# Scores of the first query tile: two of three split-precision passes as one matmul over both halves of the keys

**Trace summary.** How to read it: one execution, slowest core, us unless ns; L and a number is a source line. 1 busy time by engine, 2 the same in 40 slices (tenths; PEclk the granted TensorE clock), 3 DMA queues, 4 the chain that set the end, 5 groups by cost and what they waited for, 6 DMA issues and landing times.

```text
span 1562.9 us, 25667 instructions
## 1 busy us (share of the span) xinstructions
PE 1526.4 (98%) x8368; PEld 1327.8 (85%) x8368; DVE 1314.5 (84%) x2815; ACT 1131.0 (72%) x2517; POOL 964.7 (62%) x1210
## 2 busy tenths in 40 slices
PE   7999999999999999999999999999999999999996
PEld 6778888888888888888888888888888877888885
DVE  6888888888888888888888888888888877888876
ACT  5777787778777777777777777777777866555552
POOL 2667666766676667666766676667566744544454
PEclk9999999999999999999999999999999999999999
DMA  8444555546554645465546545554656541111100
GB/s 289 86 85 88 89 115 90 98 83 118 101 89 89 115 88 88 89 116 91 99 83 124 92 88 102 102 89 88 117 101 129 102 125 41 42 52 43 41 15 27
DMA packets 458613, 144.81 MB, mean 93 GB/s; under 512 B 435440, under 2 KB 449776, under 8 KB 458480
## 3 DMA queue, kind: packets, MB, share of 16 engines
q1 hardware_dynamic: 458480, 143.18, 47.4%
HBM read 25.70 MB, written 8.39 MB: 22 GB/s over the span
## 4 chain that ended last, share of the span: by engine, by line
PE 58%; DVE 19%; ACT 13%; issue 6%; DMA 3%; POOL 0%; DVEq 0%; SPq 0%; ACTq 0%
PE ring L791 28%; PE ring L865 9%; PE ring L1388 9%; PE out_ps L879 6%; ACT probs L512 5%; PE out_ps L1405 5%; DVE probs L700 4%; DVE pT_lo L687 4%; ACT half_hi L476 2%; DMA turned_hi<-half_hi 2%; DVE kT_lo L673 2%; ACT kT_hi L458 2%; ACT zT_hi L458 2%; DVE v_lo L673 1%; DVE probs L706 1%
## 5 line engine op out<-in xcount | busy, mean ns | idle before, releaser
L421 POOL TENSOR_TENSOR half_lo<-probs,half_hi 128x512 f16<-128x512 f32 (+3 forms) x512 | 508.1, 1023 | 19.3 <-DMA turned_lo<-half_lo 16.1
L415 POOL TENSOR_SCALAR probs<-probs,row_inv 128x512 f32<-128x512 f32 (+3 forms) x512 | 265.0, 537 | 405.5 <-DVE row_inv L709 405.5
L512 ACT ACTIVATE probs<-probs,neg_max 128x512 f32<-128x512 f32 (+3 forms) x512 | 284.7, 556 | 272.6 <-DVE neg_max L706 272.1
L706 DVE CUSTOM_DVE_ANT_0 probs<-probs,key_rel 128x512 f32<-128x512 f32 (+3 forms) x512 | 265.7, 537 | 56.6 <-DVE probs L700 2.0
L700 DVE TENSOR_SCALAR probs<-ring 128x512 f32<-128x512 f32 (+1 forms) x384 | 227.2, 592 | 2.4 <-POOL half_lo L421 1.4
L476 ACT CAST half_hi<-probs 128x512 f16<-128x512 f32 (+3 forms) x512 | 207.7, 457 | 3.1 <-DMA turned_hi<-half_hi 2.3
L482 ACT ACTIVATE pT_hi<-turned_hi 128x1664 fp32r<-128x1664 f16 x128 | 204.4, 1597 | 0.0
L1061 POOL TENSOR_TENSOR kept_lo<-hid,kept_hi 128x512 fp32r<-128x512 f32 x64 | 106.0, 1684 | 146.1 <-ACT kept_hi L1125 146.1
L687 DVE TENSOR_SCALAR pT_lo<-turned_lo 128x1664 fp32r<-128x1664 f16 x128 | 177.2, 1384 | 1.9 <-DMA turned_lo<-half_lo 1.8
L791 PE MATMUL ring<-kT_hi,qT_hi 128*128 128x512 f32 (+3 forms) x512 | 168.1, 328 | 7.4 <-DVE kT_lo L673 7.4
L865 PE MATMUL ring<-pT_lo,v_hi 128*128 128x512 f32 (+3 forms) x512 | 165.6, 323 | 0.0
(11 more groups left out here) (154 smaller groups left out, 4051.8 us busy)
## 6 DMA issues: line engine op xcount, KB each, us to landing
xin<-x SPq DMA_DIRECT2D x8, 512.0 KB, 4.7
out<-y_out SPq DMA_DIRECT2D x8, 512.0 KB, 2.9
attn_T<-out_T SPq DMA_DIRECT2D x7, 512.0 KB, 3.9
x<-x SPq DMA_DIRECT2D x7, 512.0 KB, 4.0
attn_in<-attn_T SPq DMA_DIRECT2D x7, 512.0 KB, 4.9
wq_raw<-wqT SPq DMA_DIRECT2D x4, 512.0 KB, 10.3
wk_raw<-wkT SPq DMA_DIRECT2D x4, 512.0 KB, 11.0
wv_raw<-wvT SPq DMA_DIRECT2D x4, 512.0 KB, 11.0
```

Source lines behind the costliest of these rows:

```text
L415: pool.tensor_scalar(blk, blk, row_inv[:, n:n + 1], PROB_SCALE, ALU.mult, ALU.mult).then_inc(probs_ready, 1)
L421: pool.tensor_tensor(half[1][:, cols], probs[:, AREA[i]:AREA[i] + WIDTH[i]], half[0][:, cols], ALU.subtract).then_inc(half_lo_ready, 1)
L512: act.activation(blk, blk, ACT.Exp, bias=neg_max[:, i:i + 1], scale=-1.0, accum_out=row_sum[:, n:n + 1]).then_inc(exp_done, 1)
L706: dve.tensor_tensor_reduce(blk, blk, key_rel[:, S - WIDTH[i]:S], -SLOPE[h], 3e38, ALU.add, ALU.min, neg_max[:, i:i + 1]).then_inc(max_read ...
```

**Timings so far.**

| | before |
|---|---|
| time, median of 3 runs (range) | 1566.42 us (1566.06 to 1566.47) |
| profiled execution: time, span | 1564.96 us, 1562.9 us |
| TensorE busy | 1526.4 us (98%), 8368 matmuls |
| TensorE weight loads busy | 1327.8 us (85%) |
| VectorE busy | 1314.5 us (84%) |
| ScalarE busy | 1131.0 us (72%) |
| GpSimd busy | 964.7 us (62%) |
| mean granted TensorE clock | 0.996 |

**Computes.**

```python
q = (h @ Wq.T).reshape(b, s, 16, 128)
k = (h @ Wk.T).reshape(b, s, 16, 128)
v = (h @ Wv.T).reshape(b, s, 16, 128)
scores = jnp.einsum('bqhd,bkhd->bhqk', q, k) / math.sqrt(128)
scores = jnp.clip(scores, -1024.0, 1024.0)
scores = scores + alibi_and_causal_mask
attn = softmax(scores, axis=-1)
z = jnp.einsum('bhqk,bkhd->bqhd', attn, v)
```

**Change tried.** For query tile 0 the high and low parts of the keys are taken as one moving operand of 2 x 128 columns. One matmul with the high part of q writes high times high into columns 0 to 127 of the bank and high times low into columns 384 to 511. A second matmul adds low times high to columns 0 to 127. The two parts stand in different columns, so they are added afterwards: ScalarE copies columns 384 to 511 to `probs`, and VectorE adds columns 0 to 127 of the bank to that and clips the sum. Tile 0 moves from tile 2's bank to tile 1's, so the banks hold 512, 384 and 256 + 128 columns. ScalarE's copy waits until GpSimd has read all of the previous head's `probs`. Both parts of kT become one tensor at the addresses they had.

```diff
--- before.py
+++ after.py
@@ -46,13 +46,16 @@
 
 
 AREA = {3: 0, 2: 512, 0: 896, 1: 1024}
-BANKS = [[3], [2, 0], [1]]
-BANK_COLS = [(0, 512), (512, 1024), (1024, 1280)]
+
+BANKS = [[3], [2], [0, 1]]
+BANK_COLS = [(0, 512), (512, 896), (896, 1280)]
+NARROW = slice(0, P)
+NARROW_REST = slice(384, 384 + P)
 BLOCK_ORDER = [3, 2, 0, 1]
 WIDTH = {i: P * (i + 1) for i in range(TT)}
 TRI = 1280
 
-BLOCKS_DONE = [1, 3, 4]
+BLOCKS_DONE = [1, 2, 4]
 
 
 PLACES = 13
@@ -181,7 +184,8 @@
     wo = [at(f"wo_{s}", [P, H, D], F32R) for s in ("hi", "lo")]
     hT = shared["hT"]
     qT = [at(f"qT_{s}", [P, S], F32R) for s in ("hi", "lo")]
-    kT = [at(f"kT_{s}", [P, S], F32R) for s in ("hi", "lo")]
+    kT_both = at("kT_hi", [P, 2, S], F32R)
+    kT = [kT_both[:, s, :] for s in range(2)]
     zT = [at(f"zT_{s}", [P, S], F32R) for s in ("hi", "lo")]
     v = [at(f"v_{s}", [P, 2, TT, 2 * DH], F32R) for s in ("hi", "lo")]
     pT = [at(f"pT_{s}", [P, PLACES, P], F32R) for s in ("hi", "lo")]
@@ -249,6 +253,8 @@
     ring_hi = sem("ring_hi")
     ring_freed = sem("ring_freed")
     max_ready = sem("max_ready")
+    narrow_steps = sem("narrow_steps")
+    narrow_copied = sem("narrow_copied")
     exp_done = sem("exp_done")
     inv_ready = sem("inv_ready")
     probs_ready = sem("probs_ready")
@@ -506,6 +512,11 @@
                 pick_gates(0)
             if g == HEADS - 1:
                 gate_up_his(3)
+
+            if g > 0:
+                act.wait_ge(half_lo_ready, g * TT)
+            act.wait_ge(ring_filled, USE["s", g, 2] + 1)
+            act.copy(probs[:, AREA[0]:AREA[0] + P], ring[USE["s", g, 2] % RING][:, NARROW_REST]).then_inc(narrow_copied, 1)
             for n, i in enumerate(BLOCK_ORDER):
                 blk = probs[:, AREA[i]:AREA[i] + WIDTH[i]]
                 act.wait_ge(max_ready, g * TT + n + 1)
@@ -519,7 +530,7 @@
                 pT_hi(g)
             half_hi(g, 0)
             if ahead:
-                hi(("k", g + 1), kT[0][:, :])
+                hi(("k", g + 1), kT[0])
             for n in range(1, TT):
                 half_hi(g, n)
             if ahead:
@@ -549,7 +560,7 @@
         weight_hi([2, 3, 4])
         hi(("q", 0), qT[0][:, :], slope_scale(0))
         weight_hi([5])
-        hi(("k", 0), kT[0][:, :])
+        hi(("k", 0), kT[0])
         hi(("v", 0), v_part(0, 0))
         weight_hi([6])
         for g in range(HEADS):
@@ -697,9 +708,19 @@
 
                     dve.wait_ge(half_lo_ready, g * TT - TT + BLOCKS_DONE[n])
                 dve.wait_ge(ring_filled, USE[use] + 1)
-                dve.tensor_scalar(probs[:, start:end], ring[USE[use] % RING][:, 0:end - start],
-                                  limit, -limit, ALU.min, ALU.max).then_inc(ring_freed, 1)
-                wait_alone(dve, ring_freed, USE[use] + 1)
+                bank = ring[USE[use] % RING]
+                if n == 2:
+                    blk = probs[:, start:start + P]
+                    dve.wait_ge(narrow_copied, g + 1)
+                    dve.tensor_scalar(probs[:, start + P:end], bank[:, P:end - start], limit, -limit, ALU.min, ALU.max)
+                    dve.tensor_tensor(blk, bank[:, NARROW], blk, ALU.add).then_inc(ring_freed, 1)
+                    dve.wait_ge(ring_freed, USE[use] + 1)
+                    dve.tensor_scalar(blk, blk, limit, -limit, ALU.min, ALU.max).then_inc(narrow_steps, 1)
+                    wait_alone(dve, narrow_steps, g + 1)
+                else:
+                    dve.tensor_scalar(probs[:, start:end], bank[:, 0:end - start],
+                                      limit, -limit, ALU.min, ALU.max).then_inc(ring_freed, 1)
+                    wait_alone(dve, ring_freed, USE[use] + 1)
                 for i in BANKS[n]:
 
                     blk = probs[:, AREA[i]:AREA[i] + WIDTH[i]]
@@ -717,7 +738,7 @@
                 modulate("ln", b + 1, b + 2)
             if ahead:
                 lo(("q", g + 1), [t[:, :] for t in qT], slope_scale(g + 1))
-                lo(("k", g + 1), [t[:, :] for t in kT])
+                lo(("k", g + 1), kT)
             if g > 0:
                 pT_lo(g)
             if g == FIRST_TURN:
@@ -750,7 +771,7 @@
         weight_lo(2)
         lo(("q", 0), [t[:, :] for t in qT], slope_scale(0))
         weight_lo(3)
-        lo(("k", 0), [t[:, :] for t in kT])
+        lo(("k", 0), kT)
         weight_lo(4)
         lo(("v", 0), [v_part(s, 0) for s in range(2)])
         dve.wait_ge(constants, 6)
@@ -848,6 +869,12 @@
                 bank = claim(("s", g, n))
                 for i in blocks:
                     rows = slice(i * P, (i + 1) * P)
+                    if i == 0:
+
+                        both = bank[:, :].rearrange("p (a n) -> p a n", n=P)[:, 0:4:3, :]
+                        pe.matmul(both, qT[0][:, rows], kT_both[:, :, 0:P], start=True, stop=False)
+                        mm = pe.matmul(bank[:, NARROW], qT[1][:, rows], kT[0][:, 0:P], start=False, stop=True)
+                        continue
                     cols = slice(AREA[i] - BANK_COLS[n][0], AREA[i] - BANK_COLS[n][0] + WIDTH[i])
                     mm = accumulate(bank[:, cols], split_passes(qT[0][:, rows], qT[1][:, rows],
                                                                 kT[0][:, 0:WIDTH[i]], kT[1][:, 0:WIDTH[i]]))
```

**Predicted.** The VectorE and ScalarE loop was taken to bound, with TensorE just under it. A 0.5 us delay of block 0's exponential, less slack, gave 0.45 us times 126 heads, 57 us: 1,623 us, between 1,598 and 1,642.

**Effect.** The edit cost 3.6% of the run time.

| | before | after |
|---|---|---|
| time, median (range) | 1566.24 us (1563.71 to 1566.47) | 1620.57 us (1619.97 to 1621.91) |
| profiled execution: time, span | 1564.96 us, 1562.9 us | 1620.44 us, 1618.5 us |
| TensorE busy | 1526.4 us, 8368 matmuls | 1556.3 us, 8240 matmuls |
| VectorE busy | 1314.5 us | 1347.8 us |
| ScalarE busy | 1131.0 us | 1176.3 us |

Both medians are over four runs here, one more of the kernel before than in the first table. The ratio is 1.0359, with a 95% interval of 1.0347 to 1.0371: the kernel became slower by about 54 us, or 0.43 us for each of 127 head-to-head steps.

A forecast was written before the change was run, and what follows sets the result against it.

The forecast's parts named there:

- TensorE is under the bound, and its saving is hidden: Attention stage: fusing the narrow passes saves TensorE about 0.1 us a head, 13 us over 128 heads, off the bounding loop.
- ScalarE's copy costs nothing: The added PSUM copy on ScalarE falls mostly into its idle time ahead of the first exponential.
- Where the loss sits: VectorE's work ahead of block 0's maximum makes block 0's exponential 0.5 us later, and all ScalarE does after it moves along.
- a second clip that is 0.13 us shorter: VectorE's second clip shrinks from 512 to 384 columns, about 0.13 us less.
- the 256-column clip ahead of block 0: This VectorE clip moves ahead of block 0, adding about 0.35 us to the next instruction.
- an add and a clip of up to 0.29 us each: VectorE's add and narrow clip ahead of block 0's maximum, worked down from the times for 256 and 512 columns.
- a gap of 0.14 us behind each: On VectorE, some 0.14 us passes after the add and after the narrow clip before the reader of each starts.
- a little slack: Taken off block 0's 0.5 us delay, leaving 0.45 us times 126 heads, 57 us.

**Why the prediction was right.**

The prediction was that the kernel takes 1,623 us, as the add and the second clip on VectorE delay one exponential in each head by some 0.45 us while TensorE's saving stays hidden. It took 1620.57 us.

**The main cause.** In every head VectorE makes the row maximum of block 0 later, and ScalarE's exponential of that block waits for it. From the second clip of a head to that exponential it is 2.04 us before the change and 2.54 us after it, each the median over all heads. ScalarE's copies of z, q and k follow in order, VectorE's low part of k follows on those, and the next head starts from there. So the delay is paid once a head. Four kernels that differ in this distance show it:

| kernel | second clip to block 0's exponential, median | that exponential to the next head's, median | the same, mean | measured time | more than before |
|---|---|---|---|---|---|
| before | 2.04 us | 9.28 us | 9.66 us | 1563.5 to 1566.2 us | |
| banks regrouped, nothing else | 2.21 us | 9.44 us | 9.79 us | 1581.84 us | 18 us |
| the change | 2.54 us | 9.77 us | 10.08 us | 1620.57 us | 54 us |
| the change, narrow clip done twice | 2.80 us | 10.04 us | 10.33 us | 1651.05 us | 87 us |

(Each difference of the last column is taken from the runs of the kernel before on the same chip.) The median head grows by as much as the distance: 0.16, 0.49 and 0.76 us for 0.17, 0.50 and 0.76 us. The mean of the changed kernel grows by less, 0.42 us. Of its 127 steps from head to head, 93 grew by 0.45 us or more, 52.1 us together, and 34 grew by less, 1.5 us together. In 24 of the 34, but in only 1 of the 93, an engine had waited in the kernel before for a DMA that transposes the probabilities. In the changed kernel 1 of the 34 still has such a wait, and GpSimd's waits for these DMAs fell from 16.1 us to 2.8 us. So in these heads the longer loop for the most part fills time that was already lost. Why 15 of the 93 grew by more than 0.6 us was not looked into.

**TensorE is under the bound, and its saving is hidden: right.** The prediction read it from waits: VectorE's clip had waited 0.5 us for a matmul in 1,200 us. The fused pass does save 0.10 us a head, and with the copy and the add left out it brought 1580.73 us against 1581.84 us for the regrouping alone, nothing that can be told from zero. That is with the banks regrouped. In the old grouping the fused matmul was not tried. There is one sign from that grouping: the regrouping puts 0.17 us on the other loop, and the median head grows by 0.16 us. Had TensorE set the pace before, a part of that would have stayed hidden. The profile page could have misled here: the chain of work that ended last runs through TensorE for 58% of the span before the change and for 19% after it.

**ScalarE's copy costs nothing: right.** Without the add, the kernel takes 1581.61 us with the copy and 1580.73 us without it. With the add it takes 1620.57 us with the copy and 1618.93 us without it (there the add takes the key positions as its second operand, and the high times low part is left out). The copy waits long for GpSimd, 104.3 us in 1,200 us, and in the head looked at it still ends before the first maximum is there, for which ScalarE waits 0.29 us more.

**Where the loss sits: right in kind, but the size came out by luck.** The prediction built the delay out of a second clip that is 0.13 us shorter, the 256-column clip ahead of block 0 (0.35 us), an add and a clip of up to 0.29 us each, and a gap of 0.14 us behind each. At their full size these terms give 0.67 us and not the 0.5 us that it states: VectorE's pass for block 0's maximum, which started at 981.97 in the kernel before, would start at 983.05 (981.97 - 0.13 + 0.35 + 0.43 + 0.43) and the exponential at 983.37, where the prediction writes 983.25. The trace of the changed kernel shows 0.49 us (2.53 against 2.04 us from the second clip to the exponential). Two of the terms were too long. The gap between add and clip was 0.03 us (1006.67 to 1006.70) and not 0.14 us, and the narrow clip, which reads SBUF and not PSUM, took 0.23 us and not 0.29 us. The add (0.28 us) and the gap in front of the maximum, where a separate instruction does the waiting (0.15 us), were right. So the terms were 0.18 us too long (0.67 against 0.49 us), the figure made from them was 0.17 us too short, and the two errors cancel. The step from 0.5 to 0.45 us for "a little slack" had no row behind it either. The slack turned out to lie in the heads that a DMA had held up, and left 0.42 us in the mean.

Both durations can be estimated from the Trainium skill. Its page "VectorE: DVE Perf Modes", in the section on the TRN2 errata, gives (N + 151)/0.96 ns for an fp32 `tensor_tensor`, checked there at 512 and 2048 elements. At 128 columns that is an estimate of 291 ns, where this trace has a mean of 281 ns. The section "The perf-mode tier table" of the same page lets an fp32 `tensor_scalar` run at twice the rate when source and target are in SBUF, but not from PSUM. With the fixed term of about 150 cycles from the errata section, an estimate for the narrow clip is (64 + 150)/0.96 = 223 ns, where the trace has a mean of 227 ns.

**A third of the loss is the regrouping.** The prediction put this into the same sum and did not set it apart. With the banks regrouped and nothing else changed the kernel takes 1581.84 us, 18 us more than the kernel before on that chip. Tile 0 had shared a bank with tile 2, so that one clip served both and its maximum was ready about 0.4 us before ScalarE could use it (982.26 against 982.70). In the new grouping a further clip of 384 columns comes before it. The add and the narrow clip then bring the other two thirds, some 36 us: the changed kernel is 54 us above the kernel before, and the same kernel with the copy and one clip, 1581.61 us, is 18 us above it on its own chip.

**It is the place and not the amount of VectorE's work.** The same add and clip of 128 columns, put beside the low part of q where VectorE waits for ScalarE, cost 3.9 us in all heads together (1585.46 against 1581.61 us). Ahead of block 0's maximum they cost some 36 us. VectorE's busy time is nearly the same in both places, 1350.2 and 1347.8 us. Off the chain the two do not wait for each other, and on it they do. That makes them 0.69 us long in place of 0.41 us, and the clip in front of them is 128 columns shorter. This dependence was not separated from the place, but the off-chain pair alone shows that 0.41 us of work in each head, 52 us in all, can cost 3.9 us.

**What to carry to other kernels.**

A busy share of 98% on TensorE did not mean that a matmul saved would be time saved: the waits showed that the loop through VectorE and ScalarE was hardly ever held by it (0.5 us in 1,200 us). When two loops run at nearly the same pace, price a change by what it puts between two neighbouring steps of the loop that isn't held, and look for the place where that engine waits anyway. A merged instruction that served two blocks at once can be worth more than the matmul that its split lets you save: here giving up the shared clip cost 18 us, and the matmul saved nothing that could be measured. And when a forecast comes out right, add its terms up again: here they gave 0.67 us a head where 0.5 us was written and 0.49 us came out.

**What the runs showed of the hardware.**

On VectorE, an instruction that needs nothing of the one before starts before that one has ended: the add starts 0.34 us after the 256-column clip, which takes 0.42 us (1006.05, 1006.39). One that waits for the result of the one before starts 0.03 to 0.04 us behind its end (the add of 0.28 us and its clip, 1006.39 and 1006.70; the two narrow clips of 0.23 us, 1009.77 and 1010.04). And where the wait is an instruction of its own in between, it is 0.15 us (the narrow clip, 1006.70, and the maximum, 1007.08). So a dependent step costs about 0.1 us more than an independent one, and a separate wait another 0.12 us.

The Trainium skill's page "VectorE: DVE Perf Modes", in the section "The DRAIN you can't avoid", measured no extra time for a semaphore after each of eight copies, and advises in its rules to minimize the number of operations and not the semaphores. Neither half decides here. Two operations more cost 3.9 us where VectorE waits anyway and some 36 us on the chain, and the waits between dependent operations did cost time, by the starts just given. For this kernel the measurement decides.
